# Mixing behind one wave, a feed-forward unit behind the next: the order of TensorE's work in a fused attention and feed-forward kernel

## The chip, the cores and the metric

One core of a Trainium2 chip runs the kernel. Times are device microseconds of one execution. The kernel before took 241.96 us, the median of 3 runs (240.89 to 242.04). Engines: TensorE (PE, matmuls; PEld, its weight loads), VectorE (DVE), ScalarE (ACT), GpSimd (POOL), SyncE (SP, DMAs).

## The reference

Input x is (16, 128, 256), as is the context c. With g1 and g2 two gates:

```python
kv = v[:, :, :, None, :] * c[:, :, None, :, :]        # v = layernorm(x), pairs of 8 heads
y = irfft(rfft(kv, 512) * k_f, 512)[..., :256]        # a causal convolution along L with k
y = y + kv * skip
x = x + tanh(g1) * einsum('bhijl,bhil->bhjl', y, c)
n = layernorm(x)
h = silu(n @ gate_w.T * gate_s) * (n @ up_w.T * up_s)  # 256 -> 704
x = x + tanh(g2) * (h @ down_w.T * down_s)             # 704 -> 256
```

The kernel computes the convolution with products instead of transforms: scores G = v (as weights) times c over a head, masked by multiplication with the Toeplitz matrix of k, and then mixed by c.

## The kernel before

The 16 groups of heads are 16 tiles of 128 rows (16 batches x 8 heads), and the steps k = 0 to 19 form a pipeline written out by hand. All engines have their own program; what orders them is semaphores. In step k:

- `scores(k, w)` (L796) makes the scores of tile k in three waves, w = 0, 1, 2. Each wave fills all four banks of `g_ps`, so wave n+1 waits until VectorE's `mask_most` (L647, instruction L654, three banks) and ScalarE's `take_quarter` (L476, L482, the fourth bank, which GpSimd's `mask_quarter` then masks) of wave n have taken them out. Waves 0 and 1 are 8 matmuls, wave 2 is 16 small ones.
- `mix(k - 1, part)` (L817, matmuls L835) sums the masked scores of tile k-1 into `out_ps`: part 0 is 3 blocks of 8 (24 matmul records), part 1 the other 5 blocks (40 records). Behind part 1 comes `mix_done`, and VectorE's `residual1(k - 1)` (L670, L677) makes x1 of it.
- `statistics2`, `center2` and `normalize2` make the second layernorm of tile k-1, and `turn_x(k - 2)` (L841) transposes that of tile k-2. ScalarE's `xT_high` (L507) and VectorE's `xT_low` (L680, L685) split it in two for products of high precision.
- `unit(pair, u)` (L871) is one of six pieces of the gate and up products for a pair of tiles: 12 matmuls for u = 0 to 4, 6 for u = 5, into bank u % 2 of `unit_ps`. ScalarE's `silu` (L517) and VectorE's `times_up` (L688, L692) finish it; unit u waits for `times_up` of unit u-2, unit 0 for `xT_low` of the second tile of the pair. `down` (L886) is the product back. Odd steps k = 3 to 17 have a pair `a` = k-3 with units 0 to 3, even steps k = 4 to 18 have `b` = k-4 with units 4 and 5 and most of `down`, and odd steps from 5 on have a remainder `r` = k-5 of `down`.
- `sum_skip(k + 1)` (L851) is a small product for the skip term of a coming tile.

VectorE's program is strictly in order: in a step it runs mask 0, mask 1, mask 2 with `residual1`, `xT_low`, `times_up` and the statistics between them, in an order given by the code from L728 on. SyncE loads tiles and makes stacked copies of v and c in DMAs some tiles ahead, GpSimd makes the low halves (`c_low`, `v_low`, `h_low`) and the inverse deviations. An even step from 4 on reads, for TensorE, `scores 0, mix part 0, turn_x, scores 1, mix part 1, unit 4, scores 2, unit 5, sum_skip, down`; an odd one from 5 on `scores 0, rest of down, mix part 0, scores 1, mix part 1, turn_x, scores 2, units 0 and 1, sum_skip, units 2 and 3`.

Of the kernel before, what the change touches and what calls it, by code (L numbers as in the profile page):

```python
# [6 lines left out]
B, D, L = 16, 128, 256  # L7
# [3 lines left out]
P = 128  # L11
# [40 lines left out]
def waves(h, w):  # L52

    return WAVES * h + w + 1
# [31 lines left out]
def a_slot(h, w):  # L86

    return h % 2 if w == 0 else w + 1


def flamingo(nc, packed, scalars, gate_up_w, down_w, down_s, out):
# [7 lines left out]
    with ExitStack() as ctx:  # L99
# [507 lines left out]
        def _(dve):  # L607
# [120 lines left out]
            for k in range(LAST + 1):  # L728
# [11 lines left out]
                if k == 3:  # L740
                    xT_low(k - 2)
                mask_most(k, 1)
                if k < 3:
                    statistics1(k + 3)
                if b is not None:
                    xT_low(k - 2)
                    residual1(k - 1)
# [9 lines left out]
                elif k <= 3:  # L757
                    residual1(k - 1)
# [8 lines left out]
                else:  # L767
                    residual1(k - 1)
# [21 lines left out]
        def _(pe):  # L790
# [26 lines left out]
            def mix(h, part):  # L817

                if not is_tile(h):
                    return
                if part == 0:
                    pe.wait_ge(cT_ready, h + 1)
                    pe.wait_ge(most_masked, waves(h, WAVES - 1))
                    pe.wait_ge(quarter_masked, waves(h, WAVES - 1))
                    if h >= 1:
                        pe.wait_ge(x1_ready, h)
                blocks = [(0, 2), (0, 3), (0, 0)] if part == 0 else [(0, 1)] + [(1, bq) for bq in range(BQ)]  # L830
                for mb, bq in blocks:
                    w, n, width = (bq // 2, bq % 2, L) if mb == 0 else (2, bq, P)
                    for rg in range(RG):
                        w_at = cT_wide[:, h % 2, mb * B + bq * RG + rg, BQ - 1 - bq:BQ - 1 - bq + QUAD]
                        last = nc.tensor.matmul(out_ps[rg * QUAD:(rg + 1) * QUAD, mb * P:L], w_at,  # L835
                                                A[:, a_slot(h, w), rg, n * width:(n + 1) * width],
                                                start=((mb, bq) == (0, 2)), stop=(mb == MB - 1 and bq == BQ - 1))
                if part == 1:
                    last.then_inc(mix_done, 1)
# [77 lines left out]
            for k in range(LAST + 1):  # L917
# [7 lines left out]
                mix(k - 1, 0)  # L925
# [3 lines left out]
                mix(k - 1, 1)  # L929
                if b is not None:  # L930
                    unit(b, 4)
                elif k == 3:
                    unit(a, 0)
                else:
                    turn_x(k - 2)
# [6 lines left out]
                elif a is not None:  # L942
                    if k > 3:
                        unit(a, 0)
# [53 lines left out]
```

## Time and profile before

| | |
|---|---|
| median of 3 runs | 241.96 us |
| the profiled execution | 241.74 us, its span 239.9 us |
| granted TensorE clock, mean | 0.943 |
| TensorE busy, matmuls / weight loads | 206.6 us (86%) / 162.6 us (68%) |
| VectorE, ScalarE, GpSimd busy | 170.8 (71%), 126.3 (53%), 154.4 us (64%) |
| DMA | 25.77 MB, mean 107 GB/s |

How to read it: the span runs from the first instruction to the last, the time of the execution lies 1.8 us above it. A row of the timeline is one instruction, or several alike: start, duration, engine, line, what is written and read, count, and in brackets the engine's idle time ahead of it with the instruction that released it. Matmuls overlap, so their durations (0.28 us for 256 columns) are longer than their spacing; lengths of work on TensorE are therefore taken from start to start.

### The profile page before, as it was taken

Reading aid. Unit: us, or ns where it says so; the run is one execution under the profiler, and the core shown is the slowest. Engines: PE = TensorE matmul, PEld = TensorE weight load, DVE = VectorE, ACT = ScalarE, POOL = GpSimd, SP = SyncE. Lnnn points to the kernel's source line nnn. Section 1 sums busy time; section 2 is a strip of 40 time slices with the busy share of each in tenths; the row PEclk is TensorE's granted clock in tenths of the full one; section 3 lists DMA queues with packets and bytes.
Section 4 is the critical chain, followed back from the end, with each engine's and each line's share of the span. In section 5 each row is a group of like instructions: output and inputs, shape, how many; then the busy total and the mean of one; then the engine's idle time right before and its main releaser. Section 6 shows DMA issues by size and latency. Waiting matters only on the chain.

```text
span 239.9 us, 6310 instructions
## 1 busy us (share of the span) xinstructions
PE 206.6 (86%) x2418; PEld 162.6 (68%) x2418; DVE 170.8 (71%) x306; ACT 126.3 (53%) x276; POOL 154.4 (64%) x187
## 2 busy tenths in 40 slices
PE   7615847597689999999999999999999999999894
PEld 7403425366477786869695969686968796878783
DVE  6689795776897868796878688777967776733331
ACT  3333748537567267646664575558554724443340
POOL 6866876774797757775796579657945754440130
PEclk9755797679999999999999999999999999999999
DMA  6789960604133151615260525221220000000101
GB/s 156 278 284 343 344 230 24 219 4 153 67 102 122 35 186 44 201 27 196 68 216 6 197 68 184 82 68 67 68 94 19 3 0 27 20 3 0 46 0 44
DMA packets 22213, 25.77 MB, mean 107 GB/s; under 512 B 2664, under 2 KB 18088, under 8 KB 22056
## 3 DMA queue, kind: packets, MB, share of 16 engines
q1 hardware_dynamic: 21616, 24.85, 31.6%
q10 hardware_dynamic: 568, 0.53, 0.7%
q8 instruction: 19, 0.31, 0.6%
q14 instruction: 10, 0.08, 0.1%
HBM read 10.69 MB, written 2.10 MB: 53 GB/s over the span
## 4 chain that ended last, share of the span: by engine, by line
PE 58%; DVE 12%; ACT 10%; issue 9%; POOL 9%; ACTq 0%; POOLq 0%; DVEq 0%
PE out_ps L835 13%; PE unit_ps L792 10%; PE unit_ps L794 8%; PE unit_ps L793 8%; PE g_ps L813 7%; PE unit_ps L902 6%; DVE A L654 4%; ACT gate L517 3%; PE out_ps L909 2%; POOL A L372 2%; DVE h L692 2%; POOL h_lo L378 2%; ACT Gs L482 2%; DVE xT_lo L685 2%; PE turn_ps L861 2%
## 5 line engine op out<-in xcount | busy, mean ns | idle before, releaser
L654 DVE TENSOR_TENSOR A<-g_ps,ins 128x1536 f32<-128x1536 f32 x48 | 84.1, 1752 | 21.5 <-PE g_ps L813 21.4
L372 POOL TENSOR_TENSOR A<-Gs,ins 128x512 f32<-128x512 f32 x48 | 61.8, 1288 | 34.7 <-ACT Gs L482 34.7
L792 PE MATMUL unit_ps<-xT_hi,wgu_hi 128*128 128x256 f32 x176 | 53.2, 302 | 4.3 <-DVE xT_lo L685 2.2
L835 PE MATMUL out_ps<-A,cT_wide 128*32 128x128 f32 (+1 forms) x1024 | 52.1, 347 | 0.0
L793 PE MATMUL unit_ps<-xT_lo,wgu_hi 128*128 128x256 f32 x176 | 49.4, 280 | 0.0
L794 PE MATMUL unit_ps<-xT_hi,wgu_lo 128*128 128x256 f32 x176 | 49.3, 280 | 0.0
L813 PE MATMUL g_ps<-c_stk,v_stk 32*128 32x128 f32 (+1 forms) x512 | 29.2, 325 | 17.3 <-DVE A L654 8.9
L378 POOL TENSOR_TENSOR h_lo<-h,h_hi 128x256 fp32r<-128x256 f32 x32 | 24.6, 770 | 27.7 <-ACT h_hi L528 27.7
L692 DVE SCALAR_TENSOR_TENSOR h<-unit_ps,scal,gate 128x256 f32<-128x256 f32 (+1 forms) x48 | 23.2, 484 | 25.5 <-ACT gate L517 25.3
L813 PEld LDWEIGHTS g_ps<-c_stk,v_stk 32*128 32x128 f32 x512 | 20.0, 200 | 31.1 <-DVE A L654 15.8
L482 ACT ACTIVATE Gs<-g_ps 128x512 f32<-128x512 f32 x48 | 28.8, 601 | 23.1 <-PE g_ps L813 22.8
L835 PEld LDWEIGHTS out_ps<-A,cT_wide 128*32 128x32 f32 x1024 | 29.4, 114 | 15.7 <-issue 5.3
L792 PEld LDWEIGHTS unit_ps<-xT_hi,wgu_hi 128*128 128x128 f32 x176 | 33.1, 188 | 8.9 <-DVE xT_lo L685 3.3
L517 ACT ACTIVATE gate<-unit_ps,scal 128x256 f32<-128x256 f32 (+1 forms) x48 | 22.3, 466 | 23.1 <-PE unit_ps L794 22.5
L793 PEld LDWEIGHTS unit_ps<-xT_lo,wgu_hi 128*128 128x128 f32 x176 | 33.2, 189 | 0.1
L794 PEld LDWEIGHTS unit_ps<-xT_hi,wgu_lo 128*128 128x128 f32 x176 | 33.1, 188 | 0.0
L792 PE MATMUL unit_ps<-wd_hi,h_hi 128*128 128x256 f32 x64 | 20.7, 323 | 1.6 <-DVE h L692 1.5
L902 PE MATMUL unit_ps<-wd,h 128*128 128x256 f32 x64 | 18.1, 389 | 0.0
L794 PE MATMUL unit_ps<-wd_hi,h_lo 128*128 128x256 f32 x64 | 18.0, 282 | 0.0
L793 PE MATMUL unit_ps<-wd_lo,h_hi 128*128 128x256 f32 x64 | 18.0, 281 | 0.0
L346 POOL TENSOR_TENSOR v_sp<-v,v_sp 128x256 fp32r<-128x256 f32 x16 | 13.9, 868 | 4.8 <-ACT v_sp L445 4.8
L528 ACT ACTIVATE h_hi<-h 128x256 fp32r<-128x256 f32 x32 | 13.3, 415 | 6.3 <-DVE h L692 6.3
(67 smaller groups left out, 295.0 us busy)
## 6 DMA issues: line engine op xcount, KB each, us to landing
ins<-packed SPq DMA_DIRECT2D x29, 256.0 KB, 3.3
c_stk<-c_sp SPq DMA_DIRECT2D x48, 128.0 KB, 2.6
v_stk<-v_sp SPq DMA_DIRECT2D x48, 128.0 KB, 2.1
out<-res SPq DMA_DIRECT2D x16, 128.0 KB, 2.5
wgu<-gate_up SPq DMA_DIRECT2D x1, 1408.0 KB, 7.2
wd<-down SPq DMA_DIRECT2D x1, 640.0 KB, 6.7
ins<-packed ACTq DMA_DIRECT2D x2, 256.0 KB, 4.4
ins<-packed SPq DMA_DIRECT2D x2, 128.0 KB, 2.6
```

The lines of the kernel that those rows point to most:

```text
L372: nc.gpsimd.tensor_tensor(by_batch(A[:, a_slot(h, w), RG - 1, :], w), by_batch(Gs[:, w, :], w), T(h, w).unsqueeze(1).broadcast_to([P, n, B ...
L378: nc.gpsimd.tensor_tensor(h_lo[:, u, :], h_all[:, u, :], h_hi[:, u, :].bitcast(F32), ALU.subtract).then_inc(h_lo_ready, 1)
L482: nc.scalar.activation(Gs[:, w, :], g_ps[:, RG - 1, :], ACT.Copy).then_inc(quarter_out, 1)
L517: nc.scalar.activation(gate[lo:P, u % 2, :], unit_ps[0:rows, u % 2, 0:TOK], ACT.Silu, scale=scal[0:rows, GS + u:GS + u + 1]).then_inc(silu ...
L654: nc.vector.tensor_tensor(by_batch(A[:, a_slot(h, w), 0:RG - 1, :].rearrange("p r n -> p (r n)"), w), by_batch(g_ps[:, 0:RG - 1, :].rearra ...
L692: nc.vector.scalar_tensor_tensor(out=h_all[lo:P, u, :], in0=unit_ps[lo:P, u % 2, at:at + TOK], scalar=scal[lo:P, US + u:US + u + 1], in1=g ...
L792: nc.tensor.matmul(dest, w_hi, a_hi, start=first, stop=False)
L793: nc.tensor.matmul(dest, w_hi, a_lo, start=False, stop=False)
L794: return nc.tensor.matmul(dest, w_lo, a_hi, start=False, stop=last)
L813: last = nc.tensor.matmul(g_ps[:, rg, n * width:(n + 1) * width], v_stk[rows, h % DEEP, bq, m], c_stk[rows, h % DEEP, bq, l], start=True, ...
L835: last = nc.tensor.matmul(out_ps[rg * QUAD:(rg + 1) * QUAD, mb * P:L], w_at, A[:, a_slot(h, w), rg, n * width:(n + 1) * width], start=((mb ...
L902: last = nc.tensor.matmul(unit_ps[:, s, 0:L], h_all[:, u, sl], wd[:, u, :], start=False, stop=(u == NU - 1))
```

## The change

TensorE now runs `mix(k - 1)` whole behind wave 0, in plain order of its blocks. `turn_x` comes behind wave 0 in even steps and in step 3, and behind wave 1 in the others. A unit stands behind wave 1 in every step from 3 on: unit 4 in even steps (as before, without half of the mix ahead of it), unit 0 in odd steps, where it stood behind wave 2 in steps from 5 on. VectorE runs `residual1(k - 1)` ahead of the mask of wave 1 in every step. Nothing else changes.

```diff
--- before.py
+++ after.py
@@ -739,12 +739,12 @@
                     skip_product(0)
                 if k == 3:
                     xT_low(k - 2)
+                residual1(k - 1)
                 mask_most(k, 1)
                 if k < 3:
                     statistics1(k + 3)
                 if b is not None:
                     xT_low(k - 2)
-                    residual1(k - 1)
                     if k == 4:
                         dve.wait_ge(wd_hi_ready, 1)
                         nc.vector.tensor_tensor(wd_lo[:, :, :], wd[:, 0:SPLIT, :], wd_hi[:, :, :].bitcast(F32),
@@ -755,7 +755,6 @@
                     times_up(b, 5)
                     statistics2(k - 1)
                 elif k <= 3:
-                    residual1(k - 1)
                     mask_most(k, 2)
                     if a is not None:
                         times_up(a, 0)
@@ -765,7 +764,6 @@
                     if a is None:
                         xT_low(k - 2)
                 else:
-                    residual1(k - 1)
                     xT_low(k - 2)
                     mask_most(k, 2)
                     if a is not None:
@@ -814,29 +812,24 @@
                                                 c_stk[rows, h % DEEP, bq, l], start=True, stop=True)
                 last.then_inc(g_done, 1)
 
-            def mix(h, part):
-                if not is_tile(h):
-                    return
-                if part == 0:
-                    pe.wait_ge(cT_ready, h + 1)
-                    pe.wait_ge(most_masked, waves(h, WAVES - 1))
-                    pe.wait_ge(quarter_masked, waves(h, WAVES - 1))
-                    if h >= 1:
-                        pe.wait_ge(x1_ready, h)
-                blocks = [(0, 2), (0, 3), (0, 0)] if part == 0 else [(0, 1)] + [(1, bq) for bq in range(BQ)]
-                for mb, bq in blocks:
-                    w, n, width = (bq // 2, bq % 2, L) if mb == 0 else (2, bq, P)
-                    for rg in range(RG):
-                        w_at = cT_wide[:, h % 2, mb * B + bq * RG + rg, BQ - 1 - bq:BQ - 1 - bq + QUAD]
-                        last = nc.tensor.matmul(out_ps[rg * QUAD:(rg + 1) * QUAD, mb * P:L], w_at,
-                                                A[:, a_slot(h, w), rg, n * width:(n + 1) * width],
-                                                start=((mb, bq) == (0, 2)), stop=(mb == MB - 1 and bq == BQ - 1))
-                if part == 1:
-                    last.then_inc(mix_done, 1)
+            def mix(h):
+                if not is_tile(h):
+                    return
+                pe.wait_ge(cT_ready, h + 1)
+                pe.wait_ge(most_masked, waves(h, WAVES - 1))
+                pe.wait_ge(quarter_masked, waves(h, WAVES - 1))
+                if h >= 1:
+                    pe.wait_ge(x1_ready, h)
+                for mb in range(MB):
+                    for bq in range(BQ):
+                        w, n, width = (bq // 2, bq % 2, L) if mb == 0 else (2, bq, P)
+                        for rg in range(RG):
+                            w_at = cT_wide[:, h % 2, mb * B + bq * RG + rg, BQ - 1 - bq:BQ - 1 - bq + QUAD]
+                            last = nc.tensor.matmul(out_ps[rg * QUAD:(rg + 1) * QUAD, mb * P:L], w_at,
+                                                    A[:, a_slot(h, w), rg, n * width:(n + 1) * width],
+                                                    start=((mb, bq) == (0, 0)), stop=(mb == MB - 1 and bq == BQ - 1))
+                last.then_inc(mix_done, 1)
 
             def turn_x(h):
                 if not is_tile(h):
@@ -922,17 +915,16 @@
                 if r is not None:
                     for s in range(2):
                         down(r, s, range(FULL, NU))
-                mix(k - 1, 0)
+                mix(k - 1)
                 if b is not None or k == 3:
                     turn_x(k - 2)
                 scores(k, 1)
-                mix(k - 1, 1)
                 if b is not None:
                     unit(b, 4)
-                elif k == 3:
+                elif k != 3:
+                    turn_x(k - 2)
+                if a is not None:
                     unit(a, 0)
-                else:
-                    turn_x(k - 2)
                 scores(k, 2)
                 if b is not None:
                     unit(b, 5)
@@ -940,8 +932,6 @@
                     for s in range(2):
                         down(b, s, range(0, FULL))
                 elif a is not None:
-                    if k > 3:
-                        unit(a, 0)
                     unit(a, 1)
                     sum_skip(k + 1)
                     unit(a, 2)
```

## Rows read from the trace of the kernel before

**Rows 1.** Part 1 of the page: busy us (share of span) xcount

```profile
PE 206.6 (86%) x2418; PEld 162.6 (68%) x2418; DVE 170.8 (71%) x306; ACT 126.3 (53%) x276; POOL 154.4 (64%) x187
```

**Rows 2.** Timeline, TensorE, step 7: start us, us, instruction [idle before]

```profile
100.86 0.51 PE L813 MATMUL g_ps<-c_stk,v_stk 32*128 32x256 f32 x8
...
102.36 1.50 PE L835 MATMUL out_ps<-A,cT_wide 128*32 128x256 f32 x24
103.80 0.51 PE L813 MATMUL g_ps<-c_stk,v_stk 32*128 32x256 f32 x8
104.23 1.51 PE L835 MATMUL out_ps<-A,cT_wide 128*32 128x256 f32 x40
105.68 0.44 PE L847 MATMUL turn_ps<-ident,xn 128*128 128x128 f32 x2
106.17 0.67 PE L813 MATMUL g_ps<-c_stk,v_stk 32*128 32x128 f32 x16
107.05 0.39 PE L792 MATMUL unit_ps<-xT_hi,wgu_hi 128*128 128x256 f32 x1 [0.22 <-DVE xT_lo L685]
...
110.25 0.47 PE L792 MATMUL unit_ps<-xT_hi,wgu_hi 128*128 128x256 f32 x1
...
112.12 0.38 PE L792 MATMUL unit_ps<-xT_hi,wgu_hi 128*128 128x256 f32 x1
```

**Rows 3.** Timeline, TensorE, step 8, and the start of step 9

```profile
113.72 0.51 PE L813 MATMUL g_ps<-c_stk,v_stk 32*128 32x256 f32 x8
...
116.52 0.51 PE L813 MATMUL g_ps<-c_stk,v_stk 32*128 32x256 f32 x8 [0.49 <-ACT Gs L482]
...
118.40 0.38 PE L792 MATMUL unit_ps<-xT_hi,wgu_hi 128*128 128x256 f32 x1
...
120.01 0.67 PE L813 MATMUL g_ps<-c_stk,v_stk 32*128 32x128 f32 x16
...
123.53 0.47 PE L792 MATMUL unit_ps<-wd_hi,h_hi 128*128 128x256 f32 x1
...
125.68 0.51 PE L813 MATMUL g_ps<-c_stk,v_stk 32*128 32x256 f32 x8
```

**Rows 4.** Timeline, VectorE, step 7 (masks L654, residual1 L677, xT_lo L685, times_up L692)

```profile
104.36 1.76 DVE L654 TENSOR_TENSOR A<-g_ps,ins 128x1536 f32<-128x1536 f32 x1 [0.51 <-PE g_ps L813]
106.03 0.48 DVE L677 SCALAR_TENSOR_TENSOR x<-out_ps,tanh_g,xs 128x256 f32<-128x256 f32 x1
106.57 0.42 DVE L685 TENSOR_TENSOR xT_lo<-turn_ps,xT_hi 128x256 fp32r<-128x256 f32 x1
...
109.28 0.48 DVE L692 SCALAR_TENSOR_TENSOR h<-unit_ps,scal,gate 128x256 f32<-128x256 f32 x1 [0.63 <-ACT gate L517]
```

**Rows 5.** Part 5 of the page, quarter copy: busy, mean ns | idle

```profile
L482 ACT ACTIVATE Gs<-g_ps 128x512 f32<-128x512 f32 x48 | 28.8, 601 | 23.1 <-PE g_ps L813 22.8
```

**Rows 6.** Timeline, TensorE, step 13 and the start of step 14

```profile
175.34 0.51 PE L813 MATMUL g_ps<-c_stk,v_stk 32*128 32x256 f32 x8
...
187.82 0.51 PE L813 MATMUL g_ps<-c_stk,v_stk 32*128 32x256 f32 x8
```

**Rows 7.** Timeline, VectorE, step 8

```profile
117.08 1.76 DVE L654 TENSOR_TENSOR A<-g_ps,ins 128x1536 f32<-128x1536 f32 x1 [0.65 <-PE g_ps L813]
...
120.62 0.48 DVE L692 SCALAR_TENSOR_TENSOR h<-unit_ps,scal,gate 128x256 f32<-128x256 f32 x1 [0.19 <-ACT gate L517]
...
122.80 0.49 DVE L692 SCALAR_TENSOR_TENSOR h<-unit_ps,scal,gate 64x256 f32<-64x256 f32 x1
```

**Rows 8.** Timeline, TensorE, wave 2 of step 1

```profile
28.92 0.67 PE L813 MATMUL g_ps<-c_stk,v_stk 32*128 32x128 f32 x16 [0.42 <-DVE A L654]
```

**Rows 9.** Stretches: length, busy us (count) per engine, granted clock (1.00: 2.4 GHz), DMA

```profile
30.00:32.00 2.00, 0.70 (x2) 0.30 (x2) 2.00 (x3) 0.63 (x2) 2.00 (x3) 1.00 0.46 121
...
37.00:39.00 2.00, 2.00 (x28) 1.28 (x32) 1.31 (x1) 1.89 (x4) 2.00 (x3) 0.50 0.03 8
```

**Rows 10.** Timeline, TensorE, wave 1 of step 2

```profile
36.84 0.80 PE L813 MATMUL g_ps<-c_stk,v_stk 32*128 32x256 f32 x8 [2.84 <-ACT Gs L482]
```

## The prediction

> **What bounds the kernel now.** I read the engine table first. The reader sees there that TensorE's matmuls are busy for 86% of the span and that every other engine has at least 29% to spare [rows 1]. Then I read TensorE's timeline in the middle of the kernel, one odd step (step 7, from 100.86 to 113.72, 12.86 us) and one even step (step 8, to 125.68, 11.96 us) [rows 2, 3]. The idle time is printed in brackets, and there is nearly none: 0.22 us ahead of unit 0 in the odd step and 0.49 us ahead of wave 1 in the even step. Each stretch of other work has another engine hidden behind it. So the time of a step is TensorE's own work plus whatever wait its order leaves open, and a change of TensorE's order has to be read wait by wait. A pair of steps takes 125.68 - 100.86 = 24.82 us, and the pairs behind and ahead of it look alike.
>
> The cover matters because all three waves of a tile go through the same four banks (g_ps). Wave n+1 may start only when VectorE's mask of wave n (most_masked) is done, and that mask takes 1.76 us [rows 4]. From a wave's first matmul on TensorE to the start of its mask pass 0.56 us (103.80 to 104.36), and a released TensorE instruction starts some 0.06 us after the releaser's end (xT_lo ends at 106.99, unit 0 starts at 107.05). So **between the starts of two waves lie at least 0.56 + 1.76 + 0.05 = 2.37 us**, 0.43 of which the wave itself fills [rows 2, 4].
>
> **The change, part by part.** No matmul is added or removed, nor any vector, scalar or GpSimd instruction, nor a DMA. What changes is TensorE's order in every step from 1 on, and on VectorE the place of residual1, which is put in front of the mask of wave 1. All times below count from the start of wave 0 of the step.
>
> *Mixing.* Its parts take 103.80 - 102.36 = 1.44 and 105.68 - 104.23 = 1.45 us [rows 2]; together 2.89 us behind wave 0. Mask 0 ends at 0.56 + 1.76 = 2.32, so wave 1 is covered with time to spare, as it was.
>
> *residual1 ahead of mask 1 on VectorE.* It waits for mix_done; behind it are queued mask 1 and all that follows. It takes 0.48 us [rows 4], and starts as the mix ends, while wave 1 needs 0.56 us to its mask. The next instruction of VectorE starts some 0.09 us before the printed end of the one ahead (106.03 against 104.36 + 1.76), so residual1 costs nothing here: mask 1 starts when wave 1 is in. What hides it is wave 1 itself; without that cover it would cost 0.4 us.
>
> *Odd steps 5 to 15 (six of them).* The mix starts at 102.36 - 100.86 = 1.50 and ends at 4.39. Wave 1 starts there, the turn of x (turn_x) at 4.83, ending at 5.27. Mask 1 runs from 4.95 to 6.71. Now **unit 0 stands directly behind the turn**, and it waits for xT_lo, which VectorE issues behind mask 1: xT_lo starts at 6.62, ends at 7.04, and unit 0 starts at 7.10. ScalarE's part is no limit: its copy of the quarter (0.60 us, [rows 5]) from 4.95 and then xT_hi, which lies within the 0.45 us between the turn's end (106.12) and xT_lo's start (106.57), are through at 6.0. TensorE stands for 7.10 - 5.27 = 1.83 us, where wave 2 could not run either. Before, half of the mix and the turn lay between wave 1 and wave 2, mask 1 was over by the time they were, and unit 0 started at 107.05 - 100.86 = 6.19.
>
> Second, wave 2 now follows unit 0. A unit in front of a wave takes 120.01 - 118.40 = 1.61 us [rows 3], so wave 2 starts at 8.71 where it stood at 106.17 - 100.86 = 5.31, its mask at 0.72 later (16 small matmuls, 0.67 and 0.05) = 9.43, and ends at 11.19. times_up of unit 0 is queued behind that mask: 11.10 to 11.58, where it started at 109.28 - 100.86 = 8.42. Unit 2 needs it (bank 0 must be free): it starts at 11.64, before 110.25 - 100.86 = 9.39. Third, what follows times_up 0 is a chain through VectorE's statistics, ScalarE's center1 and silu 1, and times_up 1, to unit 3; before it ran from 109.28 to 112.12, 2.84 us [rows 2, 4]. It now gives 11.10 + 2.84 = 13.94 against 11.26: **+2.68 us a step**. Everything after unit 3 moves with it, the entry of the next step too. That holds for steps 5, 7, 9 and 11. Steps 13 and 15 have no statistics left and are 12.48 us long [rows 6]; there unit 2's wait decides, 11.64 - 9.39 = +2.25 us.
>
> Sum of the odd steps: 4 x 2.68 + 2 x 2.25 = 15.2 us. The bounds of one: +0.91 if only unit 0's delay (7.10 against 6.19) reached the end, because wave 2 was no longer in front of it; +3.0 if ScalarE's copies also come some 0.3 us late. I take the walk's value, as each link of it is a row of this step.
>
> *Even steps 6 to 14 (five).* The mix ends at 0.44 + 2.89 = 3.33, turn_x takes some 0.4, wave 1 starts at 3.75. Before it started at 116.52 - 113.72 = 2.80, behind a wait of 0.49 for ScalarE's quarter copy; that wait goes. What is late next: mask 1 runs from 4.31 to 6.07 where it ran from 3.36 to 5.12 [rows 7], wave 2 starts at 6.12, against 6.29, so unit 4 (1.61 us from 4.18) leaves a wait of 0.3 us in place of the 0.49. But VectorE is 0.95 us late and has only the 0.4 us of residual1 and its 0.19 us of idle time to make it good. From mask 1's start to the end of the statistics it took 120.62 - 0.19 - 117.08 = 3.35 us with residual1, so 2.95 without: times_up 4 starts at about 7.21 where it was at 6.90. Mask 2 and times_up 5 follow 0.31 later: times_up 5 ends at 122.80 + 0.49 - 113.72 + 0.31 = 9.88, and the second half of the down product, which waits for it, starts at 9.94 and not at 123.53 - 113.72 = 9.81. **+0.13 us** a step for four steps; in step 14, which had no wait ahead of wave 1, +0.26: together +0.8 us. Bounds of one: -0.49 (the wait goes and nothing comes) and +0.5 (the 0.95 of mask 1 less the wait that goes).
>
> *Steps 1 to 4.* In step 1 wave 2 loses the cover of the half mix and had no slack (0.42 us of waiting for the mask, [rows 8]): it starts about 1.4 us later, and of that 0.9 reaches wave 1 of step 2. Step 2 gets back 1.2 us, since wave 2 no longer stands behind half a mix at the clock's lower level (0.50 from 37 to 39 us, [rows 9]). Step 3 has its unit behind wave 1 already and loses some 1.0 as mask 1 comes behind xT_lo; step 4 gains 0.2. Estimates from the same kind of walk: +0.5 us, between -1 and +2. Steps 16 to 19 have no waves and keep their time.
>
> *DMA and the other queues.* No DMA, and nothing on SyncE's or GpSimd's queue, changes place. SyncE's loads wait for x1_ready, which comes earlier in a step; its stacking DMAs wait for the last wave of three tiles back. Cost nothing; they are a tile ahead.
>
> The sum: 15.2 + 0.8 + 0.5 = 16.5 us. The profiled execution took 241.74 us with a span of 239.9; its time is within 0.1% of the median, 241.96. So the span becomes 256.4 and the time **258.2 us**.
>
> **The rivals.** *A, the slack absorbs it (no change).* If the matmul rows overstated how full TensorE is, a stall of 2.7 us could be worked off inside a step. By weight loads alone it is busy 68% [rows 1], so 4.1 us of 12.86 would be free, and the time would be 241.7. Against it: TensorE takes its work in order, the 12 matmuls of unit 4, with 256 columns each, fill its 1.61 us without a gap [rows 3], and the two rows of idle time in a pair are all there is. The Trainium skill, "Perfetto Trace Analysis", section "Identifying the Most-Contended Engine", says that matmul busy time is no good measure and that headroom is to be read from the weight loads; it speaks for this rival, and the trace's in-order gaps speak against it. Chance 0.02.
>
> *B, faster.* Mechanism: the wait for the quarter copy ahead of wave 1 in even steps goes (0.49 us, five steps at most, [rows 3]) and nothing takes its place, since the unit behind wave 1 covers mask 1. In odd steps that needs xT_lo to be ready by 6.13; it decides at mask 1 ending by 5.8, and it ends at 6.71. Price 5 x 0.49 = 2.4 us, time 239.3. In favour: even steps do have that order and that wait. Chance 0.03.
>
> *C, the clock falls in the new stalls.* The granted clock was at 0.50 (the level of 1.2 GHz) after an idle stretch of 2.84 us that followed thin work [rows 9, 10]. The new stretch of 1.83 us lies between dense ones. If it fell each time, a unit of 1.61 us would take twice that: 6 x 1.6 = 9.6 us more, 268 us. Against it: from 30 to 32 us TensorE was busy for only 0.70 of 2.00 us and the clock stayed at 1.00 [rows 9]; that is thinner work than a new odd step has in any 2 us but those of the stall itself. Chance 0.04.
>
> *D, only the first link.* If unit 2 and the chain behind times_up 0 are not held by mask 2, six odd steps lose 0.91 each: 6 x 0.91 + 0.8 + 0.5 = 6.8, 248.5 us. Chance 0.06.
>
> **How the numbers follow.** The forecast as worked out has 0.85. Its own range: the odd term 0.5 less a step at the low end and 0.3 more at the high end, the even term 0.3 less or 0.4 more, the start -1 to +1.5: 253 to 263 us, which leaves out B, A, D and C (0.15). About 0.5% is what a measurement of this kernel can tell from no change. Slower: 0.85 + 0.06 + 0.04 = 0.95; same 0.02; faster 0.03.
>
> **What the profile after would show.** Each odd step from 5 on has a wait of about 1.8 us of unit 0 for xT_lo, some 0.5 to 0.9 us ahead of unit 2 and of unit 3 for h; the pair of steps takes 27.6 us. The waits for the quarter copy in even steps are gone and small waits of wave 2 for mask 1 stand there. The clock stays at full in the middle. I am wrong if xT_lo does not wait behind mask 1, if unit 2 does not wait, or if the even steps shorten by more than 0.3 us each.

## The result, and the profile after

The changed kernel takes 259.39 us, the median of 4 runs (258.7 to 261.15), against 241.68 for four runs of the kernel before (240.89 to 242.04): a ratio of 1.075, 95% interval 1.071 to 1.079. It is slower, by 17.7 us. The forecast was 258.2, between 253 and 263. The profiled execution has a span of 257.5 us, 17.6 more than before. The totals agree better than the terms: the odd term, the even term and the clock missed, in both directions, and the steps below are taken one by one.

The page's engine table and its line of granted clock (40 slices, tenths of full speed):

```profile
PE 212.0 (82%) x2418; PEld 168.0 (65%) x2418; DVE 170.6 (66%) x306; ACT 125.1 (49%) x276; POOL 154.3 (60%) x187
...
PEclk9755979599999589999999999999997999999999
```

The same instructions run on every engine as in [rows 1]; TensorE's busy share fell to 82%. Its busy time rose by 5.4 us although no matmul was added; 4.4 of them lie in steps 5 and 13, where part of the work ran at a lower clock. After the start-up the clock line has two low places: a 5 and an 8 a third of the way in (step 5), and a 7 at three quarters (step 13).

TensorE's timeline of step 7, to be laid beside [rows 2]:

```profile
105.73 0.51 PE L811 MATMUL g_ps<-c_stk,v_stk 32*128 32x256 f32 x8
...
107.23 2.81 PE L829 MATMUL out_ps<-A,cT_wide 128*32 128x256 f32 x64
109.97 0.51 PE L811 MATMUL g_ps<-c_stk,v_stk 32*128 32x256 f32 x8
110.41 0.44 PE L840 MATMUL turn_ps<-ident,xn 128*128 128x128 f32 x2
112.67 0.39 PE L790 MATMUL unit_ps<-xT_hi,wgu_hi 128*128 128x256 f32 x1 [1.83 <-DVE xT_lo L685]
...
114.30 0.67 PE L811 MATMUL g_ps<-c_stk,v_stk 32*128 32x128 f32 x16
...
117.22 0.38 PE L790 MATMUL unit_ps<-xT_hi,wgu_hi 128*128 128x256 f32 x1 [0.22 <-DVE h L692]
...
119.52 0.38 PE L790 MATMUL unit_ps<-xT_hi,wgu_hi 128*128 128x256 f32 x1 [0.62 <-DVE h L692]
...
121.14 0.51 PE L811 MATMUL g_ps<-c_stk,v_stk 32*128 32x256 f32 x8
```

From 105.73 the mix ends and wave 1 starts at 4.24 us, the turn at 4.68, and then TensorE stands for 1.83 us until xT_lo lets unit 0 start at 6.94. Wave 2 follows at 8.57. Unit 2 stands for 0.22 us and starts at 11.49, unit 3 for 0.62 and starts at 13.79. The step takes 15.41 us where it took 12.86.

VectorE in the same step, beside [rows 4]:

```profile
110.11 0.48 DVE L677 SCALAR_TENSOR_TENSOR x<-out_ps,tanh_g,xs 128x256 f32<-128x256 f32 x1 [1.39 <-PE out_ps L829]
110.53 1.76 DVE L654 TENSOR_TENSOR A<-g_ps,ins 128x1536 f32<-128x1536 f32 x1
112.20 0.41 DVE L685 TENSOR_TENSOR xT_lo<-turn_ps,xT_hi 128x256 fp32r<-128x256 f32 x1
115.02 1.76 DVE L654 TENSOR_TENSOR A<-g_ps,ins 128x1536 f32<-128x1536 f32 x1 [2.40 <-PE g_ps L811]
116.70 0.47 DVE L692 SCALAR_TENSOR_TENSOR h<-unit_ps,scal,gate 128x256 f32<-128x256 f32 x1
```

residual1 runs while wave 1 is under way, mask 1 follows it without idle time at 4.80, xT_lo comes behind the mask, and times_up 0 comes behind mask 2 at 10.97.

The even step (8, from 121.14), beside [rows 3]:

```profile
124.68 0.51 PE L811 MATMUL g_ps<-c_stk,v_stk 32*128 32x256 f32 x8
...
127.06 0.67 PE L811 MATMUL g_ps<-c_stk,v_stk 32*128 32x128 f32 x16 [0.26 <-DVE A L654]
...
130.84 0.39 PE L790 MATMUL unit_ps<-wd_hi,h_hi 128*128 128x256 f32 x1
...
132.90 0.51 PE L811 MATMUL g_ps<-c_stk,v_stk 32*128 32x256 f32 x8
```

Wave 1 starts at 3.54 without a wait (before at 2.80 behind one of 0.49), wave 2 at 5.92 behind a wait of 0.26 (before 6.29), and the second half of the down product at 9.70 (before 9.81). The step takes 11.76 us, 0.20 less than before.

TensorE's waits over the whole span (us in total, times, longest):

```profile
PE g_ps L811 <- DVE A L654: 14.2, 13, 5.0
PE unit_ps L790 <- DVE xT_lo L685: 12.4, 8, 1.8
PE unit_ps L790 <- DVE h L692: 7.6, 13, 1.9
```

Before, these totals were 8.9, 2.2 and 3.1 us. The second row is mostly unit 0 behind xT_lo, the first link that the prediction names; the third has the other two, units 2 and 3 behind times_up. The first row is waves that wait for a mask: most of it in the start-up and steps 1 to 4, and some 0.25 us in each even step.

Step by step, from the start of one wave 0 to the next (step 15: to the start of the next mix, as step 16 has no wave):

| step | before | after | difference |
|---|---|---|---|
| 1, 2, 3, 4 | 8.98, 13.48, 15.63, 14.88 | 9.98, 12.09, 16.77, 14.88 | +1.00, -1.39, +1.14, 0.00 |
| 5 | 12.89 | 17.09 | +4.20 |
| 7, 9, 11 | 12.86, 12.87, 12.86 | 15.41, 15.40, 15.41 | +2.55, +2.53, +2.55 |
| 13 | 12.48 | 15.96 | +3.48 |
| 15 | 12.08 | 14.55 | +2.47 |
| 6, 8, 10, 12 | 11.92, 11.96, 11.95, 11.98 | 11.76 each | -0.16 to -0.22 |
| 14 | 11.53 | 11.58 | +0.05 |

Steps 5 and 13 stand out, and the stretches of steps 5, 7 and 13 show why (length, busy time and counts of PE, PEld, DVE, ACT, POOL, then the granted clock, DMA share, GB/s):

```profile
76.88:93.97 17.09, 15.26 (x153) 12.82 (x152) 9.92 (x19) 7.19 (x17) 8.58 (x12) 0.80 0.27 88
105.73:121.14 15.41, 12.74 (x154) 10.02 (x154) 9.44 (x18) 7.09 (x17) 7.81 (x10) 1.00 0.29 94
187.23:203.19 15.96, 13.90 (x155) 11.30 (x154) 8.71 (x14) 5.59 (x13) 6.72 (x9) 0.89 0.09 29
```

The same, us by us, around the stall of step 5, and for the 6.5 us behind it:

```profile
83.00:84.00 1.00, 0.18 (x1) 0.18 (x2) 0.77 (x2) 0.00 (x0) 1.00 (x2) 1.00 0.83 203
84.00:85.00 1.00, 1.00 (x9) 1.00 (x10) 0.00 (x0) 0.00 (x0) 0.31 (x1) 0.90 0.98 374
85.00:86.00 1.00, 1.00 (x9) 0.78 (x8) 0.00 (x0) 0.00 (x0) 0.00 (x0) 0.50 0.61 210
...
85.00:91.50 6.50, 6.50 (x40) 5.98 (x40) 3.35 (x8) 2.67 (x6) 2.52 (x3) 0.50 0.27 93
```

The clock goes to its lower level (0.50, 1.2 GHz) in the middle of unit 0, right after the stall of 1.83 us, and stays there through wave 2, unit 1 and part of unit 2. In steps 7, 9, 11 and 15 the same stall leaves it at 1.00.

### The profile page after: what moved, and what is told of

Its sections match the earlier page's. It is cut to its first block, busy times and chain, and to the rows that moved or that the text cites. A ratio compares the mean times of both kernels' runs of the same rounds, so it can differ in the third digit from the quotient of the medians.

```text
span 257.5 us, 6310 instructions
## 1 busy us (share of the span) xinstructions
PE 212.0 (82%) x2418; PEld 168.0 (65%) x2418; DVE 170.6 (66%) x306; ACT 125.1 (49%) x276; POOL 154.3 (60%) x187
## 4 chain that ended last, share of the span: by engine, by line
PE 62%; DVE 26%; issue 5%; ACT 4%; POOL 2%; DVEq 0%; POOLq 0%; ACTq 0%
PE out_ps L829 18%; DVE A L654 17%; PE unit_ps L790 10%; PE unit_ps L791 8%; PE unit_ps L792 8%; PE g_ps L811 8%; PE unit_ps L895 6%; PE out_ps L902 2%; DVE h L692 2%; DVE x L677 2%; PE turn_ps L854 2%; ACT gate L517 1%; DVE xT_lo L685 1%; PE turn_ps L840 1%; DVE wd_lo L750 1%
## 5 line engine op out<-in xcount | busy, mean ns | idle before, releaser
L654 DVE TENSOR_TENSOR A<-g_ps,ins 128x1536 f32<-128x1536 f32 x48 | 84.2, 1754 | 28.4 <-PE g_ps L811 28.4
L790 PE MATMUL unit_ps<-xT_hi,wgu_hi 128*128 128x256 f32 x176 | 55.2, 314 | 17.4 <-DVE xT_lo L685 12.4
L791 PE MATMUL unit_ps<-xT_lo,wgu_hi 128*128 128x256 f32 x176 | 50.9, 289 | 0.0
L792 PE MATMUL unit_ps<-xT_hi,wgu_lo 128*128 128x256 f32 x176 | 50.9, 289 | 0.0
L790 PEld LDWEIGHTS unit_ps<-xT_hi,wgu_hi 128*128 128x128 f32 x176 | 34.6, 197 | 24.1 <-DVE xT_lo L685 14.3
L829 PE MATMUL out_ps<-A,cT_wide 128*32 128x128 f32 (+1 forms) x1024 | 50.3, 353 | 0.0
L829 PEld LDWEIGHTS out_ps<-A,cT_wide 128*32 128x32 f32 x1024 | 31.6, 117 | 17.9 <-issue 7.7
L692 DVE SCALAR_TENSOR_TENSOR h<-unit_ps,scal,gate 128x256 f32<-128x256 f32 (+1 forms) x48 | 23.1, 482 | 19.3 <-ACT gate L517 19.1
L791 PEld LDWEIGHTS unit_ps<-xT_lo,wgu_hi 128*128 128x128 f32 x176 | 34.8, 197 | 0.1
L792 PEld LDWEIGHTS unit_ps<-xT_hi,wgu_lo 128*128 128x128 f32 x176 | 34.8, 197 | 0.0
L677 DVE SCALAR_TENSOR_TENSOR x<-out_ps,tanh_g,xs 128x256 f32<-128x256 f32 x16 | 7.7, 484 | 16.5 <-PE out_ps L829 16.5
```

The source lines that it names most:

```text
L654: nc.vector.tensor_tensor(by_batch(A[:, a_slot(h, w), 0:RG - 1, :].rearrange("p r n -> p (r n)"), w), by_batch(g_ps[:, 0:RG - 1, :].rearra ...
L692: nc.vector.scalar_tensor_tensor(out=h_all[lo:P, u, :], in0=unit_ps[lo:P, u % 2, at:at + TOK], scalar=scal[lo:P, US + u:US + u + 1], in1=g ...
L790: nc.tensor.matmul(dest, w_hi, a_hi, start=first, stop=False)
L791: nc.tensor.matmul(dest, w_hi, a_lo, start=False, stop=False)
L792: return nc.tensor.matmul(dest, w_lo, a_hi, start=False, stop=last)
```

## The experiments

The theory to test is the prediction's: the time is lost because VectorE's mask 1 now stands ahead of xT_lo and unit 0 ahead of wave 2, and the chain through mask 2 and times_up 0 adds to it. Its rivals: the mixing in one piece is what costs, or residual1's new place on VectorE. Beside them stood the question of the clock.

**The unit's place alone.** The kernel before, with unit 0 moved:

```diff
@@ TensorE, kernel before @@
                 else:
                     turn_x(k - 2)
+                    if a is not None:
+                        unit(a, 0)
                 scores(k, 2)
...
                 elif a is not None:
-                    if k > 3:
-                        unit(a, 0)
                     unit(a, 1)
```

> The kernel before with one part of the change alone: unit 0 behind wave 1 (and the turn) in odd steps from 5 on; the mixing stays in two parts, VectorE's order as before. Theory: unit 0 still starts at 6.2 us, but wave 2 only at 7.8, its mask ends at 10.3, times_up 0 starts at 10.2, unit 3 at 13.0; steps 5 to 11 take 14.6 us (+1.8), steps 13 and 15 +1.35: together +9.8, 251.5 us. Even steps stay at 11.95. Rival (whole mixing costs, the unit's place does not): 242 to 243 us.

Measured: 252.4 us (252.14 to 252.96), ratio 1.044 (1.039 to 1.049). Steps 5 to 11 take 14.63 to 14.64 us, as worked out. TensorE in step 7, which starts at 103.42:

```profile
109.61 0.39 PE L792 MATMUL unit_ps<-xT_hi,wgu_hi 128*128 128x256 f32 x1 [0.93 <-DVE xT_lo L685]
...
111.22 0.67 PE L813 MATMUL g_ps<-c_stk,v_stk 32*128 32x128 f32 x16
...
114.15 0.39 PE L792 MATMUL unit_ps<-xT_hi,wgu_hi 128*128 128x256 f32 x1 [0.21 <-DVE h L692]
...
116.44 0.38 PE L792 MATMUL unit_ps<-xT_hi,wgu_hi 128*128 128x256 f32 x1 [0.62 <-DVE h L692]
```

Unit 0 starts at 6.19, the very place it had before, but with an idle time of 0.93 us in which wave 2 ran then. Wave 2 is at 7.80, unit 3 at 13.02. So the unit's place alone costs 1.77 us in such a step, without any later xT_lo.

**The mixing without the unit.** The changed kernel, with unit 0 moved back; the mixing stays whole, and residual1 ahead of mask 1:

```diff
@@ TensorE, changed kernel @@
-                if a is not None:
+                if k == 3:
                     unit(a, 0)
                 scores(k, 2)
...
                 elif a is not None:
+                    if k > 3:
+                        unit(a, 0)
                     unit(a, 1)
```

> The changed kernel with one part undone: in odd steps from 5 on unit 0 stands behind wave 2 again; the mixing stays whole behind wave 0. Theory (the loss is unit 0 ahead of wave 2): wave 2 starts at 6.6 us of the step (mask 1 ends at 6.56), unit 0 at 7.2, times_up 0 at 9.4 and unit 3 at 12.3, so an odd step takes 13.9 us against 15.4 changed and 12.9 before; six of them give back 9 us: 248 to 250.5 us. Rival (the whole mixing is what costs): an odd step stays near 15 us, 257 us or more.

Measured: 254.72 us (254.03 to 255.28), ratio 1.053 (1.047 to 1.059), outside what was expected. Wave 2 of step 7 (start 104.69) stands where it was worked out, at 6.61 us of the step:

```profile
111.30 0.87 PE L811 MATMUL g_ps<-c_stk,v_stk 32*128 32x128 f32 x16 [1.50 <-DVE A L654]
```

Step 5 took 13.87 us as expected, but steps 7 to 13 took 15.0 to 15.3. The step's stretch, the idle us and one behind it:

```profile
104.69:120.03 15.34, 13.78 (x153) 11.50 (x153) 9.53 (x18) 7.22 (x17) 7.81 (x10) 0.89 0.29 93
110.00:111.00 1.00, 0.00 (x0) 0.00 (x0) 1.00 (x1) 0.36 (x2) 0.84 (x1) 1.00 0.10 12
112.00:113.00 1.00, 1.00 (x8) 0.90 (x5) 0.79 (x1) 0.60 (x1) 0.23 (x2) 0.50 0.95 349
```

The clock was at 0.50 right behind a stall of 1.50 us, in four of the six steps, and the units behind it ran at half speed.

**The same, with the stall filled.** To see whether the clock is all of that miss, TensorE got work to throw away while it waited for mask 1:

```diff
@@ TensorE, kernel of the run before @@
+            def fill(pair, n):
+                if pair > 0:
+                    pe.wait_ge(res_ready, pair - 1)
+                for _ in range(n):
+                    nc.tensor.matmul(unit_ps[:, 0, 0:TOK], wgu_hi[:, 0, 0:P],
+                                     wgu_hi[:, 0, 0:TOK], start=True, stop=True)
...
                 if k == 3:
                     unit(a, 0)
+                if a is not None and k > 3:
+                    fill(a, 12)
                 scores(k, 2)
```

> The kernel of the run with unit 0 back behind wave 2 (e1_unit0_back), with 12 matmuls of 256 columns whose result is thrown away ahead of wave 2 in odd steps from 5 on, in the 1.50 us in which TensorE waited for mask 1. In that run wave 2 started at 6.61 us as expected, and step 5 took 13.87, but steps 7 to 13 took 15.0 to 15.3 with a granted clock below 1. Theory (the clock's falls are all of that miss): every odd step takes 13.9 us, the clock stays at 1.00, about 249.3 us (248.5 to 250.5). Rival (the missing time is a wait of its own): odd steps stay above 15 us, 254.5 us or more.

Measured: 249.66 us (248.69 to 249.84), ratio 1.031 (1.026 to 1.036). Steps 5, 7 and 13:

```profile
78.57:92.45 13.88, 13.68 (x165) 11.47 (x164) 9.53 (x18) 6.69 (x15) 7.64 (x9) 1.00 0.27 87
104.21:118.09 13.88, 13.70 (x165) 11.49 (x164) 9.52 (x18) 7.19 (x17) 7.83 (x10) 1.00 0.30 102
181.11:194.62 13.51, 13.43 (x165) 11.43 (x164) 9.13 (x15) 6.10 (x14) 7.13 (x9) 1.00 0.11 35
```

Every odd step from 5 to 11 takes 13.88 or 13.89 us at a clock of 1.00. Twelve useless matmuls in each odd step make the kernel 5.1 us faster, and the forecast of the walk holds to 0.02 us a step. So the mixing in one piece, with residual1 ahead of mask 1, costs 1.01 us in an odd step without the unit's move: it takes from wave 2 the half mix that covered mask 1.

**The changed kernel with its stall filled.** The same filling, 14 matmuls, ahead of unit 0 in the changed kernel:

> The changed kernel; ahead of unit 0 in odd steps from 5 on TensorE runs 14 matmuls of 256 columns whose result is thrown away (into unit 0's own bank), about 1.65 of the 1.83 us in which it stood. They add work and release nothing. Theory (the granted clock fell in the stall of steps 5 and 13, which cost 1.7 and 1.0 us): every odd step takes 15.4 us (the last two 14.5 to 14.9), the clock stays at 1.00 from step 4 on, 256.5 to 257 us. Rival (the falls have another cause, or cost nothing): 259.4 us or more, by the work added.

Measured: 257.16 us (256.45 to 258.75), ratio 1.065 (1.058 to 1.071). Steps 5 and 13:

```profile
77.97:93.35 15.38, 14.38 (x167) 11.70 (x166) 9.43 (x18) 7.10 (x17) 7.85 (x10) 1.00 0.27 90
186.62:201.11 14.49, 14.12 (x167) 11.63 (x166) 8.70 (x14) 5.54 (x13) 6.70 (x8) 1.00 0.10 33
```

Step 5 takes 15.38 us in place of 17.09, step 13 14.49 in place of 15.96, and 7, 9 and 11 keep 15.40. The falls of the clock cost 1.71 + 1.47 = 3.2 us of the profiled execution of the changed kernel. The two medians differ by less, 2.2 us, and the slowest of the filled runs (258.75) meets the fastest of the others (258.7): in the profiled execution with the filling step 5 begins 1.1 us later (77.97 against 76.88), and what follows step 15 takes 0.6 us more. The four runs of the changed kernel differ in the clock too: a mean granted clock of 0.934 goes with 258.7 us, 0.927 with 259.33 and 259.45, 0.914 with 261.15.

**residual1 back behind mask 1** (VectorE's part of the change undone):

```diff
@@ VectorE, changed kernel @@
-                residual1(k - 1)
                 mask_most(k, 1)
...
                 if b is not None:
                     xT_low(k - 2)
+                    residual1(k - 1)
...
                 else:
+                    residual1(k - 1)
                     xT_low(k - 2)
```

> The changed kernel with VectorE's part undone: residual1 back behind mask 1 (where it stood before). Theory (residual1 is free ahead of mask 1, hidden behind wave 1): xT_lo and unit 0 come 0.4 us later in each odd step, times_up 4 and 5 some 0.4 later in each even step: +4.4, 263.8 us. Rival (in its new place it holds mask 1 back while VectorE waits for the mixing): the time falls, to 257 us or less.

Measured: 264.2 us (263.27 to 265.36), ratio 1.093 (1.087 to 1.099). Step 7 starts at 107.00 here; VectorE's mask 1, residual1 and xT_lo:

```profile
111.80 1.76 DVE L654 TENSOR_TENSOR A<-g_ps,ins 128x1536 f32<-128x1536 f32 x1 [1.82 <-PE g_ps L813]
113.47 0.48 DVE L677 SCALAR_TENSOR_TENSOR x<-out_ps,tanh_g,xs 128x256 f32<-128x256 f32 x1
113.86 0.41 DVE L685 TENSOR_TENSOR xT_lo<-turn_ps,xT_hi 128x256 fp32r<-128x256 f32 x1
```

Mask 1 starts at 4.80 us of the step, exactly where it starts with residual1 ahead of it, so residual1 holds nothing back there. Odd steps at full clock take 15.78 us and even ones 12.15, 0.4 more each; the clock fell in steps 5 and 9, which took 17.45 and 17.47. The one move on VectorE is a gain that the rest of the change needs.

**The second link, then the third.** In the changed kernel, times_up 0 goes ahead of mask 2 and silu 0 ahead of the quarter copy:

```diff
@@ VectorE and ScalarE, odd steps from 5 on @@
                     xT_low(k - 2)
+                    if a is not None:
+                        times_up(a, 0)
                     mask_most(k, 2)
-                    if a is not None:
-                        times_up(a, 0)
...
+                    if k > 3 and a is not None:
+                        silu(a, 0)
                     take_quarter(k, 2)
```

> The changed kernel, with times_up of unit 0 ahead of mask 2 on VectorE, and its silu ahead of the quarter copy on ScalarE (odd steps from 5 on): it takes away the second link, unit 2's wait for mask 2 through times_up 0. Theory (the third link, statistics, center1, silu 1, times_up 1, stands right behind it): unit 2 starts at 11.3 in place of 11.5 without a wait, mask 2 ends at 11.3, unit 3 still waits and starts at 13.65 in place of 13.8; -0.15 us in steps 5 to 11, -0.3 in 13 and 15: 258 to 259 us. Rival (the second link alone makes the step): unit 3 comes 1.5 us earlier, 250 to 252 us.

Measured: 259.42 us (258.9 to 260.22), ratio 1.073 (1.068 to 1.078). Steps 7 and 9 take 15.28 and 15.27 us, 0.13 less, as expected. Unit 2 no longer waits; unit 3 does, for 0.98 us:

```profile
119.04 0.38 PE L793 MATMUL unit_ps<-xT_hi,wgu_hi 128*128 128x256 f32 x1 [0.98 <-DVE h L695]
```

It starts at 13.66. Steps 11 and 15 had a fall of the clock in this profile beside step 5 (step 11 took 16.52 us). A median that is not below the changed kernel's fits that: the mean granted clock of its four runs is 0.920 or 0.921, of the changed kernel's 0.914 to 0.934. Then the third link too:

```diff
@@ ScalarE and VectorE, odd steps from 5 on @@
-                    center1(k + 3)
                     if a is not None:
                         silu(a, 1)
+                    center1(k + 3)
...
-                    statistics1(k + 3)
                     if a is not None:
                         times_up(a, 1)
+                    statistics1(k + 3)
```

> The run with times_up 0 first (e5_times_up_first), and the third link taken away too: silu 1 ahead of center1 on ScalarE, times_up 1 ahead of the statistics on VectorE. Theory: unit 3 follows unit 2 without a wait at 12.7, an odd step with statistics takes 14.3 us (15.4 changed, 12.9 before); what stays is the first link, 1.8 us of standing at unit 0 less the small waits that the kernel before had. 4 x 1.1 + 2 x 0.3 = 5.0 us less than changed, 254 us (253 to 255.5 with the clock's falls). Rival: the chain is not what holds unit 3, the time stays at 258 us or more.

Measured: 260.75 us (259.99 to 261.86), ratio 1.078 (1.073 to 1.084), a miss. The odd steps did what was expected and more: 9 and 11 take 14.06 and 14.05 us. But the even steps went from 11.76 to 12.8. TensorE in step 8:

```profile
126.89 0.51 PE L817 MATMUL g_ps<-c_stk,v_stk 32*128 32x256 f32 x8 [0.64 <-ACT Gs L482]
...
131.58 0.35 PE L796 MATMUL unit_ps<-wd_hi,h_hi 128*128 128x256 f32 x1 [0.33 <-POOL h_lo L378]
```

ScalarE in the same step, the second layernorm and the quarter copy of wave 0:

```profile
124.98 0.51 ACT L498 ACTIVATE xn<-xn,rstd 128x256 f32<-128x256 f32 x1 [1.05 <-POOL rstd L332]
...
126.16 0.59 ACT L482 ACTIVATE Gs<-g_ps 128x512 f32<-128x512 f32 x1
```

Wave 1 waits for the quarter copy again and the down product waits for h_lo. The rows show how the first of these comes about: the statistics now stand behind times_up 1, what is made from them comes late in turn, ScalarE waits 1.05 us for GpSimd's inverse deviation, and the quarter copy stands behind that in ScalarE's queue, at 3.52 us of the step (122.64) where it was at 2.06. A pair of steps takes 26.87 us against 27.16, and the clock fell in steps 5, 7, 13 and 15. The third link is shown; its removal pays in odd steps only.

**The even part of the change alone.** The kernel before with the mixing whole and residual1 ahead of mask 1 in even steps from 6 on:

```diff
@@ TensorE and VectorE, kernel before @@
                 mix(k - 1, 0)
+                if b is not None and k > 4:
+                    mix(k - 1, 1)
...
                 scores(k, 1)
-                mix(k - 1, 1)
+                if b is None or k == 4:
+                    mix(k - 1, 1)
...
+                if b is not None and k > 4:
+                    residual1(k - 1)
                 mask_most(k, 1)
```

> The kernel before with the change in even steps from 6 on alone: the mixing whole behind wave 0, residual1 ahead of mask 1; steps 1 to 5 and all odd steps as before. Theory (the even part is a small gain, a wait of 0.5 us against one of 0.3 behind wave 1): steps 6 to 12 take 11.76 us in place of 11.95, step 14 +0.05: 0.75 us less, 240.9 us. Rival (the even part costs too, hidden in the changed kernel by what the odd steps do): 242 us or more.

Measured: 241.38 us (240.18 to 241.9), ratio 0.997 (0.995 to 0.999). Even steps take 11.75 or 11.76 us, odd ones 12.87 to 12.88 as before. This part of the change is a gain, a little less than the 0.75 us expected.

**A version below both.** On top of it, in odd steps the turn of x goes ahead of the second half of the mixing, and xT_lo ahead of residual1:

```diff
@@ TensorE and VectorE, odd steps from 5 on @@
                 scores(k, 1)
+                if k > 3 and b is None:
+                    turn_x(k - 2)
                 if b is None or k == 4:
                     mix(k - 1, 1)
...
                 else:
-                    residual1(k - 1)
                     xT_low(k - 2)
+                    residual1(k - 1)
```

> The even part alone (b1_even_only), and in odd steps from 5 on the turn of x directly behind wave 1, ahead of the second half of the mixing, with xT_lo ahead of residual1 on VectorE; unit 0 stays behind wave 2. It takes away the 0.21 us for which unit 0 waited for xT_lo. Expected: unit 0 starts at 5.9 us of the step in place of 6.2, each odd step is 0.25 us shorter: 6 x 0.25 = 1.5 less than the even part alone, 239.4 us, below the kernel before. If the wait moves on to times_up 1, as the third link would have it, steps 5 to 11 keep their 12.86 and only 13 and 15 gain: 240.4 us.

Measured: 239.45 us (239.09 to 239.97), ratio 0.990 (0.988 to 0.992). Waves 1 and 2, the turn between them, and the start of the next step:

```profile
103.61 0.51 PE L816 MATMUL g_ps<-c_stk,v_stk 32*128 32x256 f32 x8
104.04 0.44 PE L850 MATMUL turn_ps<-ident,xn 128*128 128x128 f32 x2
...
105.98 0.67 PE L816 MATMUL g_ps<-c_stk,v_stk 32*128 32x128 f32 x16
...
113.26 0.51 PE L816 MATMUL g_ps<-c_stk,v_stk 32*128 32x256 f32 x8
```

No wait is printed at unit 0 any more, and an odd step takes 12.58 us (from 100.68). Silu 1 and times_up 1 ahead of the statistics, on top of that:

> The run with the turn early (b3_turn_early), and silu 1 ahead of center1, times_up 1 ahead of the statistics (odd steps from 5 on). In the run with both links taken away (e7_both_links) this shortened odd steps and gave 1.06 us back in each even step, where wave 1 waited for the quarter copy again and down waited. Here odd steps should take 12.35 us; if even steps pay 1.06 as there, four pairs lose 0.8 each: 241.5 to 242.5 us; if they do not, 238.5 us.

Measured: 242.01 us (240.99 to 243.12), ratio 1.000 (0.998 to 1.002). Odd steps take 12.2 us and even ones 12.8: the same exchange as in the changed kernel, 0.4 us won for 1.07 lost.

**The start.** Last, work to throw away in the two long stalls of step 2:

```diff
@@ TensorE, version below both @@
+                if k == 2:
+                    fill(12)
                 scores(k, 1)
...
+                    if k == 2:
+                        fill(14)
                     sum_skip(k + 1)
```

> The run with the turn early (b3_turn_early), and in step 2 12 and 14 matmuls whose result is thrown away (128 x 128, into a bank that no unit uses yet), in the two stretches of about 2.9 and 3.1 us in which TensorE stood ahead of wave 1 and of the skip product; after them the kernel before ran at a granted clock of 0.50 for 3.5 and 6.8 us. Expected: the clock stays at 1.00 through steps 2 and 3; step 3's wave 0, half mix and wave 1 take half as long, some 2 us less: 237.5 us. If TensorE's clock is not what holds step 3 (VectorE's products for the weights are as late), 239.4 us.

Measured: 238.13 us (237.68 to 239.49), ratio 0.986 (0.983 to 0.988). From 37 to 39 us, beside [rows 9]:

```profile
37.00:39.00 2.00, 2.00 (x36) 1.56 (x38) 0.65 (x1) 2.00 (x6) 1.27 (x2) 1.00 0.43 141
```

Step 2 takes 11.92 us in place of 13.46 (its second half mix 1.51, where the kernel before has 2.79), but step 3 gives little, 15.33 us in place of 15.65. Its wave 0, half mix and wave 1:

```profile
44.93 0.51 PE L816 MATMUL g_ps<-c_stk,v_stk 32*128 32x256 f32 x8
45.37 1.50 PE L838 MATMUL out_ps<-A,cT_wide 128*32 128x256 f32 x24
...
49.18 0.51 PE L816 MATMUL g_ps<-c_stk,v_stk 32*128 32x256 f32 x8 [1.94 <-DVE A L654]
```

TensorE is now early and stands 1.94 us for VectorE's mask, which comes behind 2.02 us of its products for the weights. Step 4 even takes 0.2 us more (15.09): there the clock fell to 0.50, from 65.6 us on, behind two stalls of 1.08 and 0.90 us that left it at 1.00 in the run without the filling. Both outcomes that were named came half true: 1.3 us, not 2.

## Why the prediction was right, and where it was not

*The bound and its method.* The time is TensorE's in-order work plus the waits that the order leaves, and the rows of one odd and one even step foretold the waits. Link 1, unit 0 behind xT_lo behind mask 1: forecast a stall of 1.83 us, measured 1.83. Link 2, unit 2 behind times_up 0 behind mask 2: forecast at 11.64 us of the step, measured 11.49. Link 3, unit 3: forecast 13.94, measured 13.79. The idle time ahead of units 2 and 3 was put at 0.5 to 0.9 us each; it is 0.22 and 0.62, as only the starts had been worked out. Rival D, that only link 1 reaches the end, fell: with links 2 and 3 taken away an odd step takes 14.05 us and not 15.41.

*The odd term*, 15.2 us, was mis-sized by a little. Steps 7, 9 and 11 lost 2.53 to 2.55, not 2.68; step 5 with its stall filled loses 2.49 (15.38 against 12.89), step 13 in the same run 2.01 (14.49 against 12.48), step 15 2.47. Together 14.6 us. The step that failed is "together 2.89 us behind wave 0": the two parts of the mixing were added start to start, and in one piece it takes 109.97 - 107.23 = 2.74 us. Each of the two spans holds a change to other work, and the joined piece has one less; that this is the reason was not tested by itself.

*The even term* came out with the wrong sign: +0.13 us a step forecast, -0.19 measured, and +0.05 for step 14 in place of +0.26; together -0.7 in place of +0.8. The walk was right in kind (wave 2 stands 0.26 us behind mask 1, forecast 0.3), but wave 1 and what hangs on it are 0.21 us earlier than worked out: 0.15 by the mixing in one piece, the rest because the turn takes 0.37 us where 0.42 was allowed for. The second half of the down product starts at 9.70, not 9.94, and from there to the end of the step pass 2.06 us where 2.15 passed before ([rows 3]), which the walk took as equal. In a step where a wait replaces a wait of nearly its size, that decides the sign. The even part alone, on the chip, is a gain of 0.3%.

*The start*: forecast +0.5, measured +0.08 ahead of step 1 and +1.00 - 1.39 + 1.14 in steps 1 to 3, +0.8 in all. Step 4 gave nothing where 0.2 was said. The single steps (+0.9, -1.2, +1.0) were close.

*The clock* was a step that failed. The text gave rival C 0.04 and said that the clock stays at full in the middle. It fell behind two of the six stalls, at a cost of 3.2 us by the run with the stalls filled. What misled was, as far as the rows tell, the stretch from 30 to 32 us in [rows 9], thin work that left the clock at full: its idle time was two pieces, of 1.07 and 0.71 us, and it is one place, not a bound. The price of 1.6 us a fall came out near (1.71 and 1.47), but not for the reason given, one unit at half speed, and in that it was luck: in step 5 the low clock lasted for 6.5 us, TensorE was busy for 15.26 - 12.74 = 2.5 us more than in step 7, and the 0.22 and 0.62 us of waiting ahead of units 2 and 3 went. The chance was wrong, and so was its form, a fall in every stall or in none.

*The sum.* 14.6 - 0.7 + 0.8 + 3.2 and -0.3 in the last steps give the 17.6 us of the two spans. The forecast, 15.2 + 0.8 + 0.5 = 16.5, is within 1.1 of it, but by luck: 2.1 us too much in the odd and even terms stood against 3.2 of clock that it left out.

*Rival A*, that slack absorbs a stall, would have read the headroom from the weight loads. They are busy for 65% now, and the stalls came through: 2.67 us of waiting in step 7 where there was 0.22, and a step 2.55 us longer. The Trainium skill, "Perfetto Trace Analysis", section "Identifying the Most-Contended Engine", asks for that reading of headroom. The trace does not agree where waits are concerned: a weight-load share of 68% left no room that took up a wait. As a measure of distance from the roofline no run here tests it. *Rival B* was half real: in even steps the wait did go and the step is shorter, 0.7 us in all and not 2.4; odd steps decided the sign as described, with mask 1 ending at 6.56, later than the 5.8 that B needs.

Parts of the odd step at full clock, from the experiments:

| odd step with statistics | us |
|---|---|
| before | 12.87 |
| mixing in one piece, residual1 first | 13.88 (+1.01) |
| unit 0 behind wave 1 | 14.64 (+1.77) |
| both (the change) | 15.40 (+2.53) |
| both, links 2 and 3 taken away (the even steps then lose 1.06) | 14.05 (+1.18) |

## What to carry to other kernels

Where several waves go through the same banks, the work between two waves has to be at least as long as the other engine takes to empty them, 2.38 us here from the start of one wave to the start of the next (124.68 to 127.06); moving work from behind one wave to behind another only moves the stall unless every gap stays covered, and what is moved must not itself wait for something queued behind that emptying. Walk one step of each kind from the starts in the timeline, follow the late instruction on through the queues to the end of the step, and take pieces that are joined from a row that has them joined. Ask of each new stall what the clock does behind it: where it fell here, a stall of 1.83 us cost 1.5 to 1.7 us beyond its own length.

## What the runs showed of the hardware that was not expected

A stall of 1.83 us in otherwise dense work sometimes takes the clock to its lower level and sometimes not, in one execution and at the same place of the program's pattern: in steps 5 and 13 but not in 7, 9, 11 and 15 of the changed kernel, in 5, 11 and 15 of the run with times_up 0 first, in 5, 7, 13 and 15 of the run with both links taken away. One of 2.22 us, in the run with residual1 back, did it in steps 5 and 9 of six; one of 1.50 us, followed by the thin work of a wave 2, in four of six. In step 4, ahead of the down product, a stall of 1.88 or 1.89 us did it in three runs (unit 0 back, the same with the filling, which begins with step 5, and both links taken away) and not in four others, the changed kernel among them. Two stalls in a row in step 4, of 1.08 or 1.09 and 0.90 us, did it in two runs (the unit's place alone, and the start filled) and not in the kernel before. What picks the step is left open. No stall from step 5 on that was filled with matmuls whose result is thrown away was followed by a fall, and the program was 2.2 us (257.16 against 259.39) and 5.1 us (249.66 against 254.72) faster.

The Trainium skill, "TensorE: Matmul & The Clock Gate", section "Loop structure matters more than you think", says in substance that it is the loop nest that decides whether the matmuls keep the clock. The rows here bear that out in part: the same matmuls in another order ran at 0.50 in steps 5 and 13, where they had not before; but steps 7, 9 and 11 have the same order and the same stall and kept 1.00.
